# Rows between the first two stages stored unpadded, both halves as one 1 KB run, and the DMA issues of the second stage exchanged between Sync and ScalarE

### What does this kernel compute?

```python
def _gn(v, G=32, eps=1e-5):
    B_, C_, H_, W_ = v.shape
    g = v.reshape(B_, G, C_ // G, H_, W_)
    m = jnp.mean(g, axis=(2, 3, 4), keepdims=True)
    s = jnp.var(g, axis=(2, 3, 4), keepdims=True)
    return ((g - m) / jnp.sqrt(s + eps)).reshape(v.shape)
...
    qkv = jnp.einsum('bchw,oc->bohw', x, qkv_w[:, :, 0, 0, 0])
    qkv = _conv3d(qkv[:, :, None], qkv_dw_w, groups=3 * c, pad=1)[:, :, 0]
...
    q, k, v = jnp.split(qkv, 3, axis=1)
    q = _l2norm(q.reshape(b, heads, cpg, hw))
    k = _l2norm(k.reshape(b, heads, cpg, hw))
    v = v.reshape(b, heads, cpg, hw)
    g = jax.nn.relu(jnp.einsum('bchw,oc->bohw', x, gate_w1[:, :, 0, 0]) + gate_b1[None, :, None, None])
    g = jax.nn.sigmoid(jnp.einsum('bchw,oc->bohw', g, gate_w2[:, :, 0, 0]) + gate_b2[None, :, None, None])
...
    attn = jnp.einsum('bhcn,bhdn->bhcd', q, k) * temperature
```

### What does the change do?

The scratch tensor u loses its padding: a row of one half was W + 2 = 130 floats (520 B), and is now 128. The evicted tiles are laid out so that the same row of both halves lies together, and one store writes both, a run of 256 floats (1 KB). For this the order of the work in a step becomes tile by tile with both halves of each. There is one buffer for each of the five tiles, where there were two, one for each half. The store of a tile is issued once both halves are evicted.

In the second stage the convolution works without padding: the middle offset comes first and starts the sum over all columns, the other two add to 127 columns of each row. The group's load is one DMA over 128 partitions, where it was two over 64, and ScalarE issues it after its evictions of a group; Sync issues the stores of ot, which ScalarE issued. The staging of v has three buffers where it had two. The head products are placed one group later.

```diff
-    NBANK, NX, NS, NU, NG = 6, NJ + 2, 3, 2, 3
+    NBANK, NX, NS, NG = 6, NJ + 2, 3, 3
...
-        tasks += [(n, m, e) for e in range(2) for m in (("g",) if n < OWN else ("g",) + tuple(range(NM + 1)))]
+        tasks += [(n, m, e) for m in (("g",) if n < OWN else ("g",) + tuple(range(NM + 1))) for e in range(2)]
...
-        ut = st.sb("ut", [M, NU, NM, TR, W + 2])
-        ul = st.sb("ul", [REST, NU, TR, W + 2])
+        ut = st.sb("ut", [M, NM, TR, 2, W])
+        ul = st.sb("ul", [REST, TR, 2, W])
...
-            def store(n, e):
-
-                a, v = evacuated(of_step[n][(NM + 2) * (e + 1) - 1])
+            def store(n, m):
+
+                a, v = evacuated(of_step[n][2 * m + 3])
                 sp.wait_ge(act_out, a)
                 sp.wait_ge(dve_out, v)
-                i = 2 * (n - OWN) + e
                 rows = slice(TR * (n - OWN), TR * (n - OWN + 1))
-                for m in range(NM):
-                    sp.dma_start(u[rows, M * m:M * m + M, e, :].rearrange("r p w -> p r w"), ut[:, i % NU, m]).then_inc(stored[i % NU], 16)
-                sp.dma_start(u[rows, NM * M:C3, e, :].rearrange("r p w -> p r w"), ul[:, i % NU]).then_inc(stored[i % NU], 16)
+                tile = ul[:, :, :, :] if m == NM else ut[:, m]
+                sp.dma_start(u[rows, M * m:min(M * m + M, C3)].rearrange("r p b w -> p r (b w)"),
+                             tile.rearrange("p r b w -> p r (b w)")).then_inc(stored[m], 16)
...
-                for e in range(2):
-                    store(n, e)
+                for m in range(NM + 1):
+                    store(n, m)
...
-        def slot_free(engine, n, e):
-
-            i = 2 * (n - OWN) + e
-            if i >= NU:
-                engine.wait_ge(stored[i % NU], 16 * (NM + 1) * (i // NU))
+        def slot_free(engine, n, m):
+
+            if n > OWN:
+                engine.wait_ge(stored[m], 16 * (n - OWN))
...
-        it = st.sb("it", [128, NI, GK, 2, W + 2])
+        it = st.sb("it", [128, NI, GK, 2, W])
...
-        vt = st.sb("vt", [128, 2, GK, 2 * W])
+        vt = st.sb("vt", [128, NV, GK, 2 * W])
...
+        def load(engine, n):
+
+            c0 = first_channel(n)
+            engine.dma_start(it[:, n % NI].rearrange("p c b w -> p (c b w)"),
+                             u[:, c0:c0 + GC].rearrange("r (i c) b w -> i r (c b w)", i=2)).then_inc(loaded[n % NI], 16)
...
-            def load(n):
-                for i in range(2):
-                    c0 = first_channel(n) + GK * i
-                    sp.dma_start(it[64 * i:64 * i + 64, n % NI].rearrange("p c b w -> p (c b w)"),
-                                 u[:, c0:c0 + GK].rearrange("r c b w -> r (c b w)")).then_inc(loaded[n % NI], 16)
...
-                    load(n + NI)
...
+                    continue
+                triple = n // PER
+                sp.wait_ge(act_out, act_units(NU * n + 1))
+                sp.wait_ge(dve_out, dve_units(NU * n + 1))
+                if n % PER == PER - 1:
                     c0 = first_channel(PER * triple)
                     for tile in range(c0 // 128, (c0 + CPG - 1) // 128 + 1):
                         sp.wait_ge(seam_stored[tile], 16)
                     sp.dma_start(ot[63:65, triple % NTR, :, 0:W], img_rows[63:65, c0:c0 + CPG, :]).then_inc(fixed, 16)
+                c0 = first_channel(n)
+                for r in (0, 65):
+                    sp.dma_start(img_rows[r:r + 63, c0:c0 + GC, :], group_rows(n)[r:r + 63]).then_inc(stored[triple % NTR], 16)
...
-                        for dx in range(3):
+                        for dx in (1, 0, 2):
+                            to, of = slice(dx == 0, W - (dx == 2)), slice(dx == 2, W - (dx == 0))
                             for i in range(2):
                                 rows = slice(64 * i, 64 * i + 64)
                                 for j in range(2):
                                     at = 4 * part + 2 * s + j
-                                    last = mm(po[k % NPAIR][64 * j:64 * j + 64, i, 2 * W * s:2 * W * (s + 1)].rearrange("p (b w) -> p b w", b=2),
-                                              tt[rows, n % NT, 3 * at + dx, 0:64], it[rows, n % NI, at, :, dx:dx + W],
-                                              start=dx == 0, stop=dx == 2, skip_group_check=True)
+                                    out = po[k % NPAIR][64 * j:64 * j + 64, i, 2 * W * s:2 * W * (s + 1)].rearrange("p (b w) -> p b w", b=2)
+                                    last = mm(out[:, :, to], tt[rows, n % NT, 3 * at + dx, 0:64], it[rows, n % NI, at, :, of],
+                                              start=dx == 1, stop=dx == 2, skip_group_check=True)
...
+            for n in range(NI):
+                load(act, n)
...
-                    act.wait_ge(act_out, act_units(NU * n + 1))
-                    act.wait_ge(dve_out, dve_units(NU * n + 1))
-                    c0 = first_channel(n)
-                    for r in (0, 65):
-                        act.dma_start(img_rows[r:r + 63, c0:c0 + GC, :], group_rows(n)[r:r + 63]).then_inc(stored[triple % NTR], 16)
                 else:
                     staging_free(act, n)
                     act.wait_ge(product, NU * n + 1)
                     nc.scalar.activation(*whole(n, 0), ACT.Copy).then_inc(act_out, 1)
+                if n + NI < NG:
+                    act.wait_ge(product, NU * (n + 1))
+                    load(act, n + NI)
...
-    u = scratch("u", (H // 2, C3, 2, W + 2))
+    u = scratch("u", (H // 2, C3, 2, W))
```

More of the change, by code:

```diff
@@ L165, in normed_pointwise @@
         w_loaded = [st.sem(f"w_loaded{k}") for k in range(2)]
-        stored = [st.sem(f"stored{k}") for k in range(NU)]
+        stored = [st.sem(f"stored{m}") for m in range(NM + 1)]
         high, low_p, low_v, product, act_out, dve_out, z_done, sig_done = map(
             st.sem, ("high", "low_p", "low_v", "product", "act_out", "dve_out", "z_done", "sig_done"))
-        reduced, stats, averaged, rooted, shifted, ready, main_ready, biased, blanked, edged = map(
-            st.sem, ("reduced", "stats", "averaged", "rooted", "shifted", "ready", "main_ready", "biased", "blanked", "edged"))
+        reduced, stats, averaged, rooted, shifted, ready, main_ready, biased, blanked = map(
+            st.sem, ("reduced", "stats", "averaged", "rooted", "shifted", "ready", "main_ready", "biased", "blanked"))
         NWL = 16 * 7
@@ L217, in _ @@
                 load_swapped(k)
-            sp.wait_ge(edged, 1)
             for n in range(OWN, N):
@@ L228, in _ @@
             sp.wait_ge(gsum_stored, 16)
-            for k in range(NU):
-                sp.wait_ge(stored[k], 16 * (NM + 1) * len(range(k, 2 * NJ, NU)))
+            for m in range(NM + 1):
+                sp.wait_ge(stored[m], 16 * NJ)
         @block.gpsimd
@@ L236, in _ @@
             pool.wait_ge(blanked, 2)
[L237 to L240, removed]
             for n in range(N):
@@ L329, in target @@
         def target(k):
-            n, m, e = tasks[k]
-            i = 2 * (n - OWN) + e
-            return (ul[:, i % NU] if m == NM else ut[:, i % NU, m])[:, :, 1:W + 1]
+            _, m, e = tasks[k]
+            return ul[:, :, e] if m == NM else ut[:, m, :, e]
         def bank(k):
@@ L401, in _ @@
                     else:
-                        slot_free(act, n, e)
+                        slot_free(act, n, m)
                         nc.scalar.activation(target(k), bank(k), ACT.Identity, bias=column(k)).then_inc(act_out, 1)
@@ L534, in _ @@
                     if by[k] == "dve":
-                        slot_free(dve, n, tasks[k][2])
+                        slot_free(dve, n, tasks[k][1])
                         dve.wait_ge(product, k + 1)
@@ L552, in depthwise_and_scores @@
 def depthwise_and_scores(nc, u, dww, turned_w, band_mask, temperature, d, attn_d):
-    NTR, NI, NT, NPAIR = 3, 3, 3, 3
+    NTR, NI, NT, NPAIR, NV = 3, 3, 3, 3, 3
     GK = GC // 2
@@ L559, in depthwise_and_scores @@
     SQUARE_LAG, REDUCE_LAG = 4, 5
-    GRAMS, NORMS, SCORES = ({2 * PER * (hd + 1) + lag: hd for hd in range(HEADS)} for lag in (1, 5, 6))
+    GRAMS, NORMS, SCORES = ({2 * PER * (hd + 1) + lag: hd for hd in range(HEADS)} for lag in (2, 5, 6))
     img = image(d)
@@ L611, in depthwise_and_scores @@
         stored = [st.sem(f"stored{k}") for k in range(NTR)]
-        v_stored = [st.sem(f"v_stored{h}") for h in range(2)]
+        v_stored = [st.sem(f"v_stored{h}") for h in range(NV)]
         block = st.block()
@@ L637, in whole @@
         def whole(n, part):
-            rows = vt[:, n % 2].rearrange("p (i q s) f -> p i q (s f)", i=2, q=NU)
+            rows = vt[:, n % NV].rearrange("p (i q s) f -> p i q (s f)", i=2, q=NU)
             return rows[:, :, part], po[(NU * n + part) % NPAIR][:, :, :]
@@ L651, in staging_free @@
             k = n - NQK
-            if k >= 2:
-                engine.wait_ge(v_stored[n % 2], 64 * (k // 2))
+            if k >= NV:
+                engine.wait_ge(v_stored[n % NV], 64 * (k // NV))
```

(35 more changed lines are left out.)

### Where does the old version spend its time?

One profiled execution on the slowest core, in us unless ns is written; L12 is line 12 of the kernel. 1 busy time (PEld: TensorE's weight loads), 2 busy tenths in 40 slices (PEclk: granted clock), 3 DMA queues, 4 the chain that ended last, 5 costly groups with the idle time before them and its releaser, 6 DMA issues. The chain is left out here.

```text
span 2053.7 us, 25821 instructions; the slowest of 8 cores (2033.0 to 2053.7 us)
## 1 busy us (share of the span) xinstructions
PE 1374.4 (67%) x9964; PEld 863.1 (42%) x9964; DVE 1299.0 (63%) x1628; ACT 767.3 (37%) x1081; POOL 426.7 (21%) x361
## 2 busy tenths in 40 slices
PE   0899886667666357766865577688729576623777
PEld 0555564445444235654634333422217455421333
DVE  6888832222221246666526999457668699978995
ACT  1788732222221023434214455200013256665663
POOL 1566511111100097000002323000025322100010
PEclk9999888888888679888985788878769777866988
DMA  8566499999999878677777999599943234234452
GB/s 294 186 210 204 129 96 99 101 102 103 103 96 94 162 202 214 178 202 197 199 206 182 261 246 245 152 276 294 287 120 117 78 128 155 96 130 162 154 167 94
DMA packets 254531, 345.15 MB, mean 168 GB/s; under 512 B 18612, under 2 KB 198009, under 8 KB 249669
## 3 DMA queue, kind: packets, MB, share of 16 engines
q1 hardware_dynamic: 161977, 249.20, 59.0%
q10 hardware_dynamic: 80016, 51.16, 9.3%
q0 software_dynamic: 12416, 43.13, 8.1%
HBM read 216.35 MB, written 127.08 MB: 167 GB/s over the span
## 5 line engine op out<-in xcount | busy, mean ns | idle before, releaser
L754 PE MATMUL dw_p<-dw_it,dw_tt 64*64 64x256 f32 x3456 | 221.6, 415 | 146.4 <-ACT dw_ot L810 66.6
L244 POOL TENSOR_TENSOR np_xs<-np_xt,np_xs 128x1024 fp32r<-128x1024 f32 x64 | 167.6, 2624 | 419.7 <-ACT np_xs L366 312.7
L754 PEld LDWEIGHTS dw_p<-dw_it,dw_tt 64*64 64x64 f32 x3456 | 141.0, 148 | 224.3 <-ACT dw_ot L810 72.2
L537 DVE TENSOR_SCALAR np_ut<-np_p,np_mb 128x512 f32<-128x512 f32 x64 | 45.3, 747 | 263.3 <-DMA u<-np_ul 254.7
L1045 PE MATMUL bc_p<-bc_z,bc_wc 128*32 128x256 f32 x2304 | 141.5, 411 | 59.5 <-DVE bc_z L1104 50.8
L1104 DVE STREAM_TRANSPOSE bc_z<-bc_xp 128x1536 f32<-128x1536 f32 x56 | 157.3, 2913 | 11.9 <-DMA bc_xp<-d 11.9
L1240 PE MATMUL ap_p<-ap_vt,ap_pw 96*96 96x512 f32 x256 | 139.1, 708 | 32.5 <-DMA ap_xt<-in_x 32.5
L313 PE MATMUL np_p<-np_xs,np_mw 128*128 128x512 f32 (+1 forms) x160 | 79.8, 499 | 118.7 <-ACT np_ut L403 117.3
L403 ACT ACTIVATE np_ut<-np_p,np_mb 128x512 f32<-128x512 f32 x64 | 40.9, 685 | 301.1 <-DMA u<-np_ul 294.0
L417 DVE BATCH_NORM_STATS2 np_bn<-np_xt 128x6 f32<-128x512 f32 x192 | 119.8, 678 | 22.9 <-DMA np_xt<-in_x_tiles 22.6
L1045 PEld LDWEIGHTS bc_p<-bc_z,bc_wc 128*32 128x32 f32 x2304 | 82.9, 118 | 118.1 <-DVE bc_z L1104 53.7
(11 more groups left out here) (403 smaller groups left out, 3259.4 us busy)
## 6 DMA issues: line engine op xcount, KB each, us to landing
np_xt<-in_x_tiles SPq DMA_DIRECT2D x64, 768.0 KB, 4.8
dw_it<-u SPq DMA_DIRECT2D x72, 520.0 KB, 7.9
u<-np_ut SPq DMA_DIRECT2D x128, 260.0 KB, 14.0
d<-dw_ot ACTq DMA_DIRECT2D x48, 504.0 KB
bc_xp<-d SPq DMA_DIRECT2D x100, 144.0 KB, 6.8
bc_xp<-d POOLq DMA_DIRECT2D x48, 288.0 KB, 7.2
t<-bc_xt ACTq DMA_DIRECT2D x16, 768.0 KB, 7.3
ap_vt<-d SPq DMA_DIRECT2D x16, 768.0 KB, 19.3
```

What stands on the lines that cost most here:

```text
L244: nc.gpsimd.tensor_tensor(xs[:, n % NS, 1, 0:3:2, :], tile_of(n)[:, 0:3:2, :], plain(xs[:, n % NS, 0, 0:3:2, :]), ALU.subtract).then_inc(l ...
L754: last = mm(po[k % NPAIR][64 * j:64 * j + 64, i, 2 * W * s:2 * W * (s + 1)].rearrange("p (b w) -> p b w", b=2), tt[rows, n % NT, 3 * at + ...
```

### How long did it take before?

| | before |
|---|---|
| time, median of 3 runs | 2062.72 us (2055.17 to 2064.14) |
| time of the profiled execution | 2055.48 us |
| its span on the slowest core (7) | 2053.7 us |
| PE, DVE, ACT, POOL busy | 67%, 63%, 37%, 21% |
| own image in the first stage, matmuls and evictions | 257 to 668 us |
| second stage | about 690 to 1076 us |
| DMA packets | 254531, 345.15 MB; 198009 of them under 2 KB |

### What did the forecast say?

The prediction took DMA to bound the first stage's last quarter, with PE becoming the bound after the change. Its sum was 2063 - 110 (first stage) - 50 (second stage) = 1903 us, given as 1900 us, range 1845 to 1955 us.

### What happened to the run time?

Run time went up by 15.7%.

| | before | after |
|---|---|---|
| time, median | 2060.28 us (2055.17 to 2064.14, 4 runs) | 2385.02 us (2379.85 to 2433.03, 4 runs) |
| ratio to before | | 1.157, 95% interval 1.1528 to 1.1611 |
| span of the profiled execution (core 7) | 2053.7 us | 2385.3 us |
| start to the second stage's first load (core 7) | 684.7 us | 490.4 us |
| from there to the third stage's first load | 402.7 us | 933.8 us |

The kernel became 15.7% slower. The ratio leaves out the execution of 2433.03 us, in which the cores of one die had a lower granted clock. By stretch the span changed by -194.3 + 531.1 - 5.2 = +331.6 us: the first stage won more than was forecast, and the second lost 2.7 times that.

A forecast was written before the change was run, and what follows sets the result against it.

The forecast's parts named there:

- The DMA engines bound the own image's part of the first stage, and 1 KB runs free it.: First stage's last quarter: DMA bound, 411 us at share 1.18; 41 MB in aligned 1 KB runs take some 160 us.
- PE then sets the pace and the part takes 300 us, 110 saved.: First stage's last quarter: PE becomes the bound, 1022 matmuls take 304 us; taken as 300 us, 110 us saved.
- One buffer for each output tile is enough.: First stage's evictions: one buffer per tile suffices when a store lands well inside an 18 us step.
- In the second stage the same bytes move in the same time: Second stage's loads: the same bytes move; of PE's 48 us of load waits, 5 us saved.
- The strongest way to the other side: First stage: 1 KB runs cost as much per byte, 16 steps wait some 5 us more; about 2143 us; slower had 0.03.
- the 50 us forecast for the second stage: Second stage: 45 us from PE's eviction waits and 5 us from its load waits, together 50 us saved.
- Moving ScalarE's store issues to Sync saves 45 us.: Second stage: with ScalarE's store issues on Sync, 45 of PE's 66.6 us waiting for ACT's evictions are saved.
- The total: Whole kernel: 2063 - 110 - 50 = 1903 us, predicted as 1900 us, with a 0.95 chance of faster.

### Why was the prediction wrong?

The kernel was forecast at 1900 us, faster with a chance of 0.95; it took 2385.02 us against 2060.28, ratio 1.157.

**The main cause.** The change loads a group of 16 channels from u with one DMA of 128 partitions by 8 KB, whose source is arranged with the two channel halves outermost (2 x 64 x 2048 floats), where two DMAs of 64 partitions had stood. This DMA is worked by 2 of the core's 16 DMA engines: where its loads run alone they take 12.4% of the 16 engines' time, 2.0 engines' worth, and move 52 GB/s, and in the stage two of their packets were in flight for 74% of the time and three or more for 0.1%, where the same load in two DMAs had up to 16 or 17 in flight. TensorE waited 203.9 us for these loads where it had waited 48.0 us. Stores that ran beside a load were slow too, and behind them in Sync's queue stood the loads of the seam rows (rows 63 and 64, where the image's halves meet), for which the squares waited 468.2 us. The second stage grew from 386 to 935 us. On the chip of the experiments the kernel before took 2018.05 us. With the load alone put back to two DMAs, the changed kernel took 1835.94 us, 0.909 of that; with the merged load alone in the kernel before, it went from 2018.05 to 2562.39 us (one run); and with the load of the changed kernel left as one DMA, but its source read as 128 rows outermost (other bytes, the same counts and sizes), that kernel took 1802.00 us (one run).

The Trainium skill has the rule, in "DMA: Bandwidth & Descriptors", section "Why a DMA increments its semaphore by 16 and not by 1": a DMA runs on the largest number of engines, up to 16, that divides the outermost dimension above size 1 on both sides; for 128 on one side and 2 on the other that is 2. The traces agree, with the 2.0 engines' worth above and with the run that changed only the source's shape. By that rule the loss could have been read from the diff.

**Step by step.**

- *The DMA engines bound the own image's part of the first stage, and 1 KB runs free it.* Right, as far as the whole of the first stage's change shows it. 38 MB in runs of 520 B, one from each row, had taken 411 us at a DMA share of 1.18. Now, with unpadded 1 KB runs, the stretch moves 177/(0.57x16) = 19 GB/s an engine against 5; the forecast had taken 16. The new order of the work and of the buffers came with the longer runs, and no run parts them.
- *PE then sets the pace and the part takes 300 us, 110 saved.* Right mechanism, mis-sized: it took 227 us, 184 us saved. The forecast took PE's pace from a 50 us stretch in which PE stood for 7 us and its clock was 0.86, 298 ns of time for each matmul. Without gaps the clock was granted at 1.00 and 1012 matmuls took 227 us, 224 ns each. With what trails behind the last matmul, the stores among it, the second stage starts 194.3 us earlier.
- *One buffer for each output tile is enough.* Right: no eviction waited for a store, which lands in 3.2 us at the median.
- *In the second stage the same bytes move in the same time* (TensorE's waits for loads, 48 us, were to shrink by 5). This is the step that failed. The merging of two DMAs had no term in the sum; it was taken as free. The waits for loads grew to 203.9 us, and the order of the dimensions in the merged source made the stage some 550 us dearer: 935 us, against 378 us with the load in two DMAs.
- *The strongest way to the other side was sought in the first stage* (1 KB runs as dear per byte as before, 2143 us). Wrong place: the kernel did become slower, but the first stage was its gain. The sum of that case was off too: it left out the 50 us forecast for the second stage, with which 2143 us would have been 2093 us.
- *Moving ScalarE's store issues to Sync saves 45 us.* Wrong, even where the load is healthy: with the load in two DMAs, the kernel took 1835.94 us with the exchange and 1842.42 us without it. The wait went from ScalarE's own issues (squares behind them 110.1 us, then 7.0 us) to the load of the two seam rows, which now stands behind stores in Sync's queue (squares wait 101.7 us for it instead of 11.3), and PE's head products took the wait over: 54.0 us for that load, against 46.8 us less for ScalarE's evictions of ot. All of PE's waits in the stage came to 114 us with the exchange and 108 us without it. Of the 50 us forecast for the stage some 8 came with the load in two DMAs (386 to 378 us).
- *The total.* Even with the load in two DMAs it would have been near for the wrong reasons. The ratio was then 0.909, and the forecast's was 1900/2063 = 0.921; but the first stage gained 74 us more than forecast and the second some 42 us less, and the one covered the other.

### What carries over to other kernels?

Before two DMAs are merged, look at the outermost dimension of both sides: here a leading dimension of 2 in the source left the work to 2 of 16 DMA engines. The sign of it in a profile is a wait for DMA while the DMA share is low, here 0.13, or 2/16. When a slow issue is moved to another engine's queue, list what stands behind it in the new queue; the wait is moved, not removed, if something urgent does.

### What did the runs show of the hardware that was not expected?

- A store run of 520 B at a pitch of 1040 B took 411 us x 1.18 x 16 / 73,728 = 105 ns of a DMA engine's packet time, and after the change a 1 KB run took 227 us x 0.57 x 16 / 36,864 = 56 ns, both with all other traffic of the stretch counted to the stores: twice the bytes in half the time. The part of padding, of alignment and of length in this was not separated.
- A transfer on few DMA engines slows what goes through them beside it. While loads on two engines' worth ran, a packet of 8 KB took 310 ns, and a store of 504 KB moved 0.06 MB in 20 us, 3 GB/s, one 512 B packet for each of 8 KB. Sync's queue took 73 us for six stores.
- Fewer gaps went with a higher granted clock. PE was at 0.84 while it waited for stores, at 1.00 while it ran without a gap, and in the slow second stage, where PE stood still for tens of us at a time, the windows show 0.50 (the 1.2 GHz level). PE's busy time for the second stage's same 4488 matmuls was 300 us in the slow kernels (clock 0.65 and 0.66) and 256 us with the load in two DMAs (0.84). The clock is not all of this difference, as the kernel before had 271 us at 0.87; its part was not separated.
